# Three small differences from VectorE to GpSimd, and one exponential ahead of two casts on ScalarE, in a two-layer attention kernel on one core

## The chip, the cores and the metric

The kernel runs on one core of one Trainium2 chip. The time is the device time of that core in microseconds (us). A core has five engines that run side by side, each its own list of instructions in order: TensorE (PE in the profile; PEld is its weight load), VectorE (DVE), ScalarE (ACT), GpSimd (POOL) and SyncE (SP, which here issues every DMA). They wait for each other by semaphores only.

## The reference

Two layers of the same form stand one behind the other; `params` holds one set of weights for each, B = 256, K = 32, F0 = 40, and both layers put out 200 fields:

```python
res = inputs                                      # (256, 40, 32)
for wq, wk, wv, cw in params:
    x0_wk = inputs * wk
    x0_wv = inputs * wv
    xi_wq = res * wq
    phi = einsum('bfk,bgk->bkfg', x0_wk, xi_wq)
    alpha = softmax(phi, axis=2)                  # over f, the 40 fields
    x = alpha * transpose(x0_wv, (0, 2, 1))[:, :, :, None]
    out = einsum('bkc,cj->bjk', x.reshape(B, K, -1), cw[0])
    outs.append(out); res = out
return concatenate(outs, axis=1).sum(axis=-1)     # (256, 400)
```

For each pair (b, k) layer 0 has a 40 by 40 table, layer 1 a 40 by 200 table. The output needs the sum over k alone, so in layer 1 the sum over k is taken before the product with `cw`; layer 0's result is needed in full, since it is layer 1's `res`.

## The kernel before, in words

The 8192 pairs (b, k) are cut into 128 tiles of 128 rows (4 values of b by 32 of k). One loop over t runs on every engine, from t = -6 to 129, and each engine's `body(t, s)` is its share of the work at t. From t = 4 to 121 it is a hardware loop with two tiles per pass, so there are 59 passes; the tiles before and behind it are written out one after the other. Inside a body the stages of several tiles stand side by side:

- **Layer 0 of tile t+5, t+4, t+3.** GpSimd makes the 40x40 products and takes the maximum off (`args0(t+5)`, L614 and L618). ScalarE takes the exponential of all 1600 columns (`exp0(t+4)`, L503). VectorE sums it (`sum0_of(t+4)`, L699) and takes the reciprocal (`recip0`, L705). GpSimd multiplies by the reciprocal and by x0_wv (`weight0(t+4)`, L623 and L625). TensorE transposes the result (`l0_transpose(t+3)`, L371), ScalarE copies it out (L509), and TensorE multiplies by `cw0` (L379). ScalarE copies the result (`out_copy`, L513).
- **q of tile t+2.** VectorE multiplies layer 0's result by wq (L715); this is q. Layer 1's table is made by TensorE in bf16 from q cut into three bf16 parts (high, middle, low), and from m, the maximum that has to be taken off, in two parts. ScalarE casts q to its high part and scales q by one factor into m (`q_cast` step 0, L528 and L529). VectorE makes m (L718) and the rest r = q - high (L719). ScalarE casts m and r (`q_cast` step 1, L532 and L533), and VectorE takes the two last differences m - cast (L722) and r - cast (L723) into `q_out`. SyncE writes `q_out` to DRAM (`write_q`, L209), and reads it one body later in the order that TensorE wants (`read_q`, L215).
- **Layer 1 of tile t.** It runs in two halves (h = 0, 1) of ten chunks each. TensorE makes a chunk by two bf16 matmuls (`arg_chunk`, L310) in one of three banks of `psA`, and ScalarE takes its exponential into `E` (`exps`, L498). A chunk's matmul waits until the exponential `ARG_BACK` chunks earlier is done: four for chunk 0, two for chunk 1. So chunk 1 of a half waits for the exponential of chunk 9 of the half before.
- **Layer 1 of tiles t-1, t-2.** TensorE sums E over the fields (`sums`, L326). VectorE takes the reciprocal (L728) and cuts it into three bf16 parts (L732 to L738). TensorE spreads them over the rows (`spread`, L337: four times a tile, six matmuls each, always into the one bank `psB`), and VectorE multiplies E by `psB` (`normalise`, L743, four times a tile). Each `spread` waits until the `normalise` before it has read `psB`. TensorE sums over k (`ksum`, L352 and L357), ScalarE copies that out (L540) and SyncE stores it (L221, L224).

The order of each engine's list is written out by hand. VectorE's is: reciprocal chain, the first two L743, L718, L719, the small maximum of layer 0 (L687 to L695), L722, L723, L699, L705, the third and fourth L743, L715. ScalarE's second half of a body is: chunks 0 to 2, L532, L533, L503, chunks 3 to 8, L513, chunk 9. TensorE's second half ends with chunk 9 and `spread(t-1, 1, 1)`, and the next body begins with chunks 0 and 1. GpSimd's is: L606 (three small products), `build_v` (L597), `weight0`, `args0`. SyncE's is: the loads of the next tile (L203, L215), store of layer 0's output (L228), store of z (L221, L224), `write_q` (L209). Behind body 123 SyncE also loads the first part of `cw1`, 2441.4 KB in one DMA (L244).

Of the kernel before, what the change touches and what calls it, by code (L numbers as in the profile page):

```python
# [6 lines left out]
G = J  # L7
# [19 lines left out]
CHUNKS = FA * 2  # L27
ARG_BANK = [0, 1, 2, 0, 1, 2, 0, 1, 2, 1]
ARG_BACK = [4, 2, 4, 3, 3, 3, 3, 3, 3, 2]
Q_STEPS, Q_CASTS = 5, 4  # L30
MISC = 6
Z_DMAS = 8
FIRST, LOOP0, LOOP1, END = -6, 4, 122, TILES + 2
# [2 lines left out]
def live(T):  # L36
    return not isinstance(T, int) or 0 <= T < TILES


def pos(n):  # L40
    return not isinstance(n, int) or n > 0
# [6 lines left out]
def cin_kernel(nc, x_rows, x_units, w_rows, wv_units, cw0, cw1, ident_d, sum_f, bcast_k, sum_k, col_mask, out):  # L48
# [3 lines left out]
    with ExitStack() as ctx:  # L52
# [6 lines left out]
        def sem(name):  # L59
            return ctx.enter_context(nc.semaphore(name))  # L60
# [96 lines left out]
        misc_done = sem("misc_done")  # L157
        misc_used = sem("misc_used")
        q_steps = sem("q_steps")
        q_casts = sem("q_casts")  # L160
        ks_stored = sem("ks_stored")
        z_loaded = [sem(f"z_loaded{n}") for n in range(2)]
# [27 lines left out]
        def _(sp):  # L190
# [13 lines left out]
                                 parts[kk // KO, kk % KO]).then_inc((a_low if kk < KK // 2 else a_high)[s], 16)  # L204

            def write_q(T, s):
                sp.wait_ge(q_steps, Q_STEPS * (T + 1))
                for lo, hi, n in ((0, 5, 0), (0, 2, 5), (0, 1, 7)):
                    sp.dma_start(q_parts[s, :, n:n + hi - lo], q_out[:, s, lo:hi]).then_inc(q_stored, 16)  # L209

# [281 lines left out]
        def _(act):  # L492
# [28 lines left out]
            def q_cast(T, s, step):  # L521

                q, m, r = (qf[:, n, :] for n in range(3))
                if step == 0:
                    act.wait_ge(q_steps, Q_STEPS * T + 1)
                    if pos(T - 1):
                        act.wait_ge(q_stored, 48 * (T - 1))
                    nc.scalar.copy(q_out[:, s, 0, :], q).then_inc(q_casts, 1)  # L528
                    nc.scalar.activation(m, q, ACT.Copy, scale=amx[:, bass.ds(T, 1)]).then_inc(q_casts, 1)  # L529
                else:  # L530
                    act.wait_ge(q_steps, Q_STEPS * T + 3)
                    nc.scalar.copy(q_out[:, s, 3, :], m).then_inc(q_casts, 1)  # L532
                    nc.scalar.copy(q_out[:, s, 1, :], r).then_inc(q_casts, 1)  # L533

# [7 lines left out]
            def body(t, s):  # L542
                T = t + 3
                for h in range(2):
                    n = 2 * t + h
                    e = (2 * s + h) % 4

                    def chunks(*cs):
                        if live(t):
                            exps(n, e, cs)  # L550

                    chunks(0, 1, 2)
                    if h == 0:
                        if live(t + 2):
                            ks_copy(t + 2)
                            q_cast(t + 2, s, 0)
                        chunks(3, 4, 5)
                        if live(T):
                            chunk_copy(T, 0)
                            chunk_copy(T, 1)  # L560
                        chunks(6)
                        if live(T):
                            chunk_copy(T, 2)
                            chunk_copy(T, 3)
                        chunks(7)
                        if live(t - 2):
                            z_copy(t - 2, s)
                        chunks(8, 9)
                    else:
                        if live(t + 2):  # L570
                            q_cast(t + 2, s, 1)
                        if live(t + 4):
                            exp0(t + 4, s)
                        chunks(3, 4, 5, 6, 7, 8)
                        if live(T):
                            out_copy(T)
                        chunks(9)
# [11 lines left out]
        def _(pool):  # L589
# [19 lines left out]
            def args0(T, s):  # L609
# [7 lines left out]
                pool.wait_ge(max_step, 2 * T + 2)  # L617
                nc.gpsimd.tensor_tensor(a3, a3, m0[:].unsqueeze(2).to_broadcast((P, F, F)), ALU.subtract).then_inc(arg0_done, 1)  # L618

            def weight0(T, s):  # L620
                a3 = arg0[:, s].rearrange("p (g f) -> p g f", f=F)
                pool.wait_ge(recip0_done, T + 1)
                nc.gpsimd.tensor_tensor(a3, a3, rec0[:].unsqueeze(2).to_broadcast((P, F, F)), ALU.mult).then_inc(norm0_done, 1)  # L623
                pool.wait_ge(norm0_done, T + 1)
                nc.gpsimd.tensor_tensor(a3, a3, s0[:, s, 2].unsqueeze(1).to_broadcast((P, F, F)), ALU.mult).then_inc(y0_done, 1)  # L625

            def body(t, s):
                if live(t + 5):
                    products0(t + 5, 1 - s)
                if live(t):  # L630
                    build_v(t, s)
                if live(t + 4):
                    weight0(t + 4, s)
                if live(t + 5):
                    args0(t + 5, 1 - s)
# [19 lines left out]
        def _(dve):  # L655
            def w(n, width):
                return w_sb[:, n * F:n * F + width]
# [46 lines left out]
                    dve.wait_ge(norm0_done, T)  # L704
                v.reciprocal(rec0[:], sum0[:]).then_inc(recip0_done, 1)  # L705

            def q_stage(T, s, step):

                q, m, r = (qf[:, n, :] for n in range(3))
                at, casts = Q_STEPS * T, Q_CASTS * T  # L710
                if step == 0:
                    dve.wait_ge(misc_used, MISC * T + 5)
                    if pos(T):
                        dve.wait_ge(q_casts, casts)
                    v.tensor_tensor(q, psM[:, 0, 0:J], w(4, G), ALU.mult).then_inc(q_steps, 1)  # L715
                elif step == 1:
                    dve.wait_ge(q_casts, casts + 2)
                    v.scalar_tensor_tensor(out=m, in0=q, scalar=amn[:, bass.ds(T, 1)], in1=m, op0=ALU.mult, op1=ALU.max).then_inc(q_steps, 1)  # L718
                    v.tensor_tensor(r, q, q_out[:, s, 0, :], ALU.subtract).then_inc(q_steps, 1)  # L719
                else:  # L720
                    dve.wait_ge(q_casts, casts + 4)
                    v.tensor_tensor(q_out[:, s, 4, :], m, q_out[:, s, 3, :], ALU.subtract).then_inc(q_steps, 1)  # L722
                    v.tensor_tensor(q_out[:, s, 2, :], r, q_out[:, s, 1, :], ALU.subtract).then_inc(q_steps, 1)  # L723

            def reciprocal(t):
                rec = psS[:, 256:256 + G]
# [18 lines left out]
            def body(t, s):  # L745
                r = live(t - 1)
                if r:
                    reciprocal(t - 1)
                    normalise(t - 1, 0, 0, 2 * (1 - s))
                    normalise(t - 1, 0, 1, 2 * (1 - s))  # L750
                if live(t + 2):
                    q_stage(t + 2, s, 1)
                if live(t + 5):
                    max0(t + 5, 1 - s)
                if live(t + 2):
                    q_stage(t + 2, s, 2)
                if live(t + 4):
                    sum0_of(t + 4, s)
                    recip0(t + 4)
                if r:  # L760
                    normalise(t - 1, 1, 0, 2 * (1 - s) + 1)
                    normalise(t - 1, 1, 1, 2 * (1 - s) + 1)
                if live(t + 3):
                    q_stage(t + 3, 1 - s, 0)

            def between(t):
                if t == FIRST:
# [76 lines left out]
```

## Time and profile before

| | us |
|---|---|
| three runs | 2886.03, 2887.24, 2887.59 |
| median | 2887.24 |
| the profiled execution | 2890.7 |
| its span in the trace | 2888.9 |

| engine | busy us | share of the span |
|---|---|---|
| PE | 2699.2 | 93% |
| PEld | 2203.7 | 76% |
| DVE | 2128.0 | 74% |
| ACT | 1850.7 | 64% |
| POOL | 1866.6 | 65% |

The granted clock of TensorE is 0.98 of full speed over the span, and 1.00 in each of the stretches of 400 us from 400 to 2400 us; there PE is busy for 393.45 to 393.63 us of 400. The DMA engines are 22 to 23% busy there.

How to read it: matmuls are pipelined and the end of one is modelled, so PE's busy time overlaps itself and hides short holes. A hole is seen better in the distance from the start of one matmul to the start of the next. In the timeline each line merges instructions of one kind that follow each other: start, length, engine, line, and how many.

### The profile page before, as it was taken

The numbers are of one execution on the slowest core, as the hardware profiler recorded it, in microseconds if no ns is written. First come the engines' busy times: TensorE is split into PE (matmuls) and PEld (weight loads), VectorE is DVE, ScalarE is ACT, GpSimd is POOL, SyncE is SP. The second block draws the span as 40 slices with busy tenths as digits, with TensorE's granted clock in tenths as the row PEclk, the third lists the DMA queues.
The fourth block names the chain that finished last, engine by engine and source line by source line (L and its number), as shares of the span: only waits on it lengthen the run. The fifth ranks groups of instructions, "written<-read, shape, count | busy, mean of one in ns | idle before, by whom it ended". The sixth has DMA issues, their size and how long they took to land.

```text
span 2888.9 us, 100907 instructions
## 1 busy us (share of the span) xinstructions
PE 2699.2 (93%) x34688; PEld 2203.7 (76%) x34688; DVE 2128.0 (74%) x2578; ACT 1850.7 (64%) x4161; POOL 1866.6 (65%) x1162
## 2 busy tenths in 40 slices
PE   1599999999999999999999999999999999999769
PEld 1477877777878778777877878787777877787469
DVE  6477777787777777777777777777777777777600
ACT  1366766676666767667666767666666767676323
POOL 6677676767677676767677676767676676764000
PEclk9699999999999999999999999999999999999889
DMA  2522222222222222222222222222222222223494
GB/s 103 194 53 50 58 45 57 51 52 52 51 52 51 58 45 58 50 53 52 51 53 50 58 45 58 49 54 52 51 52 51 56 47 58 47 56 82 90 172 86
DMA packets 402070, 180.58 MB, mean 63 GB/s; under 512 B 323507, under 2 KB 400243, under 8 KB 400371
## 3 DMA queue, kind: packets, MB, share of 16 engines
q1 hardware_dynamic: 402026, 179.96, 26.8%
q8 instruction: 31, 0.51, 0.1%
q14 instruction: 13, 0.11, 0.0%
HBM read 96.39 MB, written 83.39 MB: 62 GB/s over the span
## 4 chain that ended last, share of the span: by engine, by line
PE 79%; ACT 9%; issue 4%; DMA 2%; SPq 2%; DVE 2%; POOL 1%; ACTq 0%; POOLq 0%; DVEq 0%
PE psM L379 18%; PE psS L326 16%; PE psA L310 14%; PE psZ L352 12%; PE psB L337 8%; ACT E L498 6%; PE psZ L472 3%; PE psM L371 3%; ACT y0T L509 3%; PE psZ L357 3%; PE psM L385 2%; DMA cw_sb<-cw 1%; PE psM L482 1%; SPq L252 1%; DMA out<-ks 1%
## 5 line engine op out<-in xcount | busy, mean ns | idle before, releaser
L498 ACT ACTIVATE E<-psA 128x400 f32<-128x400 f32 x2560 | 1175.3, 507 | 563.5 <-PE psA L310 549.6
L743 DVE TENSOR_TENSOR E<-E,psB 128x2000 f32<-128x2000 f32 x512 | 1138.6, 2224 | 359.8 <-PE psB L337 359.8
L623 POOL TENSOR_TENSOR arg<-arg,rec 128x1600 f32<-128x1600 f32 x128 | 368.9, 2882 | 736.0 <-DVE rec L705 736.0
L310 PE MATMUL psA<-q_st,a_diag 128*128 128x200 bf16 x5120 | 745.2, 252 | 24.3 <-ACT E L498 12.0
L379 PE MATMUL psM<-cw_sb,y0T 124*128 124x200 f32 (+1 forms) x3328 | 730.5, 340 | 0.0
L310 PEld LDWEIGHTS psA<-q_st,a_diag 128*128 128x128 bf16 x5120 | 511.0, 119 | 156.3 <-ACT E L498 65.1
L379 PEld LDWEIGHTS psM<-cw_sb,y0T 124*128 124x128 f32 (+1 forms) x3328 | 532.1, 191 | 0.2 <-ACT y0T L509 0.2
L326 PE MATMUL psS<-E,ones_f 128*32 128x200 f32 x10240 | 489.3, 336 | 0.1
L625 POOL TENSOR_TENSOR arg<-arg,s 128x1600 f32<-128x1600 f32 x128 | 469.3, 3667 | 10.0
L352 PE MATMUL psZ<-E,v_st 128*32 128x200 f32 x8192 | 396.0, 334 | 5.0 <-DVE E L743 5.0
L326 PEld LDWEIGHTS psS<-E,ones_f 128*32 128x32 f32 x10240 | 306.0, 109 | 121.1 <-issue 0.6
L618 POOL TENSOR_TENSOR arg<-arg,m 128x1600 f32<-128x1600 f32 x128 | 376.5, 2941 | 21.4 <-POOL arg L614 20.2
L614 POOL TENSOR_TENSOR arg<-s 128x1600 f32<-128x1600 f32 x128 | 380.0, 2969 | 0.1
L337 PE MATMUL psB<-r_part,bck 128*128 128x200 bf16 x3072 | 352.0, 251 | 29.1 <-DVE E L743 11.0
L337 PEld LDWEIGHTS psB<-r_part,bck 128*128 128x128 bf16 x3072 | 245.5, 98 | 133.4 <-issue 94.2
L371 PE MATMUL psM<-ident,arg 128*124 128x128 f32 (+1 forms) x1664 | 257.6, 282 | 91.7 <-POOL arg L625 71.4
L352 PEld LDWEIGHTS psZ<-E,v_st 128*32 128x32 f32 x8192 | 266.1, 110 | 88.2 <-DVE E L743 6.4
L699 DVE TENSOR_REDUCE sum<-arg 128x40 f32<-128x1600 f32 x128 | 233.0, 1821 | 101.1 <-ACT arg L503 101.1
L509 ACT COPY y0T<-psM 124x512 f32<-124x512 f32 (+1 forms) x512 | 248.5, 520 | 65.2 <-PE psM L371 65.1
L371 PEld LDWEIGHTS psM<-ident,arg 128*124 128x124 f32 (+1 forms) x1664 | 187.1, 141 | 123.2 <-issue 49.6
L597 POOL TENSOR_TENSOR v_st<-big,wv_mask 128x256 f32<-128x256 f32 (+1 forms) x512 | 220.9, 464 | 56.5 <-PE psZ L357 56.5
L728 DVE RECIPROCAL psS<-psS 128x200 f32<-128x200 f32 x128 | 181.3, 1417 | 55.1 <-PE psS L326 55.1
(52 smaller groups left out, 1876.7 us busy)
## 6 DMA issues: line engine op xcount, KB each, us to landing
q_st<-q_parts SPq DMA_DIRECT2D x256, 200.0 KB, 3.6
a_diag<-a_parts SPq DMA_DIRECT2D x2048, 5.0 KB
q_parts<-q_out SPq DMA_DIRECT2D x128, 250.0 KB, 2.0
E<-z_dram SPq DMA_DIRECT2D x16, 1000.0 KB, 12.5
q_parts<-q_out SPq DMA_DIRECT2D x128, 100.0 KB, 2.0
z_dram<-zS SPq DMA_DIRECT2D x512, 25.0 KB, 1.6
a_parts<-E SPq DMA_DIRECT2D x8, 1280.0 KB, 12.9
z_dram<-zS SPq DMA_DIRECT2D x512, 12.5 KB, 1.4
```

Source lines behind the costliest of these rows:

```text
L310: mm = nc.tensor.matmul(psA[:, bank, j * G:(j + 1) * G], a_diag[:, s, u, :, fa], q_st[:, s, u, :], start=True, stop=True)
L326: mm = nc.tensor.matmul(psS[32 * ul:32 * ul + 32, 0:G], ones_f[:, h], E[:, e, fa, ul * G:(ul + 1) * G], start=h == 0 and fa == 0, stop=h = ...
L337: mm = nc.tensor.matmul(psB[:, j * G:(j + 1) * G], bck[:, h, 2 * p + j, :], r_part[:, n, :], start=n == 0, stop=n == 2)
L352: nc.tensor.matmul(psZ[32 * fa:32 * fa + 32, a * G:(a + 1) * G], v_st[:, s, unit(h, ul), fa, :], E[:, e, fa, ul * G:(ul + 1) * G], start=h ...
L371: mm = nc.tensor.transpose(psM[0:n, bank, (c - lo) * P:(c - lo + 1) * P], arg0[:, s_of[0], c * CH0:c * CH0 + n], ident[:])
L379: mm = nc.tensor.matmul(psM[:, 0, 0:J], y0T[0:n, c, :], cw0_sb[0:n, c, :], start=i == 0, stop=i == NCH0 - 1)
L498: nc.scalar.activation(E[:, e, c // 2, (c % 2) * 2 * G:(c % 2 + 1) * 2 * G], psA[:, ARG_BANK[c], 0:2 * G], ACT.Exp).then_inc(exp_done, 1)
L614: nc.gpsimd.tensor_tensor(a3, s0[:, s, 0].unsqueeze(2).to_broadcast((P, F, F)), s0[:, s, 1].unsqueeze(1).to_broadcast((P, F, F)), ALU.mult ...
L618: nc.gpsimd.tensor_tensor(a3, a3, m0[:].unsqueeze(2).to_broadcast((P, F, F)), ALU.subtract).then_inc(arg0_done, 1)
L623: nc.gpsimd.tensor_tensor(a3, a3, rec0[:].unsqueeze(2).to_broadcast((P, F, F)), ALU.mult).then_inc(norm0_done, 1)
L625: nc.gpsimd.tensor_tensor(a3, a3, s0[:, s, 2].unsqueeze(1).to_broadcast((P, F, F)), ALU.mult).then_inc(y0_done, 1)
L743: v.tensor_tensor(x, x, psB[:, 0:2 * G].unsqueeze(1).to_broadcast((P, FA, 2 * G)), ALU.mult).then_inc(norm_done, 1)
```

## The change

The three differences of `q_stage` (L719, L722, L723) become a function of GpSimd, `q_diff`, which stands behind `build_v` and ahead of `weight0`. They count on a semaphore of their own, `q_diffs`. ScalarE's two late casts wait for L718 (VectorE) and the first difference (GpSimd). On ScalarE `exp0(t+4)` comes ahead of these two casts. `write_q` waits for the third difference. VectorE keeps L715 (`q_product`) and L718 (`q_max`); L715 now also waits for the three differences of the tile before.

```diff
-Q_STEPS, Q_CASTS = 5, 4
+Q_STEPS, Q_DIFFS, Q_CASTS = 2, 3, 4
...
             def write_q(T, s):
-                sp.wait_ge(q_steps, Q_STEPS * (T + 1))
+                sp.wait_ge(q_diffs, Q_DIFFS * (T + 1))
...
                 else:
-                    act.wait_ge(q_steps, Q_STEPS * T + 3)
+                    act.wait_ge(q_steps, Q_STEPS * T + 2)
+                    act.wait_ge(q_diffs, Q_DIFFS * T + 1)
                     nc.scalar.copy(q_out[:, s, 3, :], m).then_inc(q_casts, 1)
...
                     else:
+                        if live(t + 4):
+                            exp0(t + 4, s)
                         if live(t + 2):
                             q_cast(t + 2, s, 1)
-                        if live(t + 4):
-                            exp0(t + 4, s)
...
+            def q_diff(T, s, step):
+                q, m, r = (qf[:, n, :] for n in range(3))
+                if step == 0:
+                    pool.wait_ge(q_casts, Q_CASTS * T + 1)
+                    nc.gpsimd.tensor_tensor(r, q, q_out[:, s, 0, :], ALU.subtract).then_inc(q_diffs, 1)
+                else:
+                    pool.wait_ge(q_casts, Q_CASTS * T + 4)
+                    nc.gpsimd.tensor_tensor(q_out[:, s, 4, :], m, q_out[:, s, 3, :], ALU.subtract).then_inc(q_diffs, 1)
+                    nc.gpsimd.tensor_tensor(q_out[:, s, 2, :], r, q_out[:, s, 1, :], ALU.subtract).then_inc(q_diffs, 1)
...
                 if live(t):
                     build_v(t, s)
+                if live(t + 2):
+                    q_diff(t + 2, s, 0)
+                    q_diff(t + 2, s, 1)
                 if live(t + 4):
                     weight0(t + 4, s)
...
-            def q_stage(T, s, step):
...
-                elif step == 1:
-                    dve.wait_ge(q_casts, casts + 2)
-                    v.scalar_tensor_tensor(out=m, in0=q, scalar=amn[:, bass.ds(T, 1)], in1=m, op0=ALU.mult, op1=ALU.max).then_inc(q_steps, 1)
-                    v.tensor_tensor(r, q, q_out[:, s, 0, :], ALU.subtract).then_inc(q_steps, 1)
-                else:
-                    dve.wait_ge(q_casts, casts + 4)
-                    v.tensor_tensor(q_out[:, s, 4, :], m, q_out[:, s, 3, :], ALU.subtract).then_inc(q_steps, 1)
-                    v.tensor_tensor(q_out[:, s, 2, :], r, q_out[:, s, 1, :], ALU.subtract).then_inc(q_steps, 1)
+            def q_product(T):
...
+                    dve.wait_ge(q_casts, Q_CASTS * T)
+                    dve.wait_ge(q_diffs, Q_DIFFS * T)
+                dve.wait_ge(misc_used, MISC * T + 5)
+                v.tensor_tensor(qf[:, 0, :], psM[:, 0, 0:J], w(4, G), ALU.mult).then_inc(q_steps, 1)
...
+                dve.wait_ge(q_casts, Q_CASTS * T + 2)
+                v.scalar_tensor_tensor(out=m, in0=q, scalar=amn[:, bass.ds(T, 1)], in1=m, op0=ALU.mult, op1=ALU.max).then_inc(q_steps, 1)
...
                 if live(t + 2):
-                    q_stage(t + 2, s, 1)
+                    q_max(t + 2)
                 if live(t + 5):
                     max0(t + 5, 1 - s)
-                if live(t + 2):
-                    q_stage(t + 2, s, 2)
```

## Rows read from the trace of the kernel before

**Rows 1.** Waits, 400 to 2400 us: who waited for whom, total us, times, longest

```profile
POOL arg L623 <- DVE rec L705: 568.4, 99, 6.0
PEld psB L337 <- DVE E L743: 20.9, 99, 0.3
```

**Rows 2.** Timeline of TensorE, written-out end of a loop's first tile (start, us, engine, line)

```profile
1228.74 0.33 PEld L310 LDWEIGHTS psA<-q_st,a_diag 128*128 128x128 bf16 x4 [0.27 <-ACT E L498]
...
1237.12 0.34 PE L310 MATMUL psA<-q_st,a_diag 128*128 128x200 bf16 x2
1237.49 0.69 PE L337 MATMUL psB<-r_part,bck 128*128 128x200 bf16 x6
1238.02 0.51 PE L310 MATMUL psA<-q_st,a_diag 128*128 128x200 bf16 x4
```

**Rows 3.** The same place one tile later, where the hardware loop turns back

```profile
1257.32 0.34 PE L310 MATMUL psA<-q_st,a_diag 128*128 128x200 bf16 x2
1257.62 0.69 PE L337 MATMUL psB<-r_part,bck 128*128 128x200 bf16 x6
1258.46 0.54 PE L310 MATMUL psA<-q_st,a_diag 128*128 128x200 bf16 x4 [0.15 <-ACT E L498]
```

**Rows 4.** Timeline of VectorE in the same tile as rows 2

```profile
1230.17 0.42 DVE L718 SCALAR_TENSOR_TENSOR qf<-qf,amn 128x200 f32<-128x200 f32 x1
...
1231.84 0.36 DVE L723 TENSOR_TENSOR q_out<-qf,q_out 128x200 bf16<-128x200 f32 x1
1233.00 1.82 DVE L699 TENSOR_REDUCE sum<-arg 128x40 f32<-128x1600 f32 x1 [0.80 <-ACT arg L503]
1234.94 0.40 DVE L705 RECIPROCAL rec<-sum 128x40 f32<-128x40 f32 x1
1235.26 2.18 DVE L743 TENSOR_TENSOR E<-E,psB 128x2000 f32<-128x2000 f32 x1
```

**Rows 5.** Timeline of ScalarE in that tile

```profile
1228.18 1.91 ACT L498 ACTIVATE E<-psA 128x400 f32<-128x400 f32 x4 [0.65 <-PE psA L310]
1230.90 0.36 ACT L532 CAST q_out<-qf 128x200 bf16<-128x200 f32 x1 [0.81 <-DVE qf L719]
...
1231.43 1.54 ACT L503 ACTIVATE arg<-arg 128x1600 f32<-128x1600 f32 x1
...
1237.32 0.33 ACT L513 COPY o<-psM 128x200 f32<-128x200 f32 x1 [0.20 <-PE psM L379]
1237.54 0.51 ACT L498 ACTIVATE E<-psA 128x400 f32<-128x400 f32 x1
```

**Rows 6.** Timeline of GpSimd in that tile, and TensorE's first L371 behind it

```profile
1227.75 1.73 POOL L597 TENSOR_TENSOR v_st<-big,wv_mask 128x256 f32<-128x256 f32 x4
1235.42 2.88 POOL L623 TENSOR_TENSOR arg<-arg,rec 128x1600 f32<-128x1600 f32 x1 [5.95 <-DVE rec L705]
1238.38 3.67 POOL L625 TENSOR_TENSOR arg<-arg,s 128x1600 f32<-128x1600 f32 x1
...
1243.09 1.04 PE L371 MATMUL psM<-ident,arg 128*124 128x128 f32 x8
```

**Rows 7.** Groups of instructions by shape, 1217.84 to 1258.3 us: GpSimd's small ones

```profile
L597 POOL TENSOR_TENSOR v_st<-big,wv_mask 128x256 f32<-128x256 f32 x4 | 2.5, 624 | 0.0
...
L606 POOL TENSOR_TENSOR s<-big,w_sb 128x120 f32<-128x120 f32 x2 | 0.9, 445 | 0.0
```

**Rows 8.** Timeline near the start: the same L719 as above, beside work of GpSimd

```profile
125.40 3.00 POOL L614 TENSOR_TENSOR arg<-s 128x1600 f32<-128x1600 f32 x1
...
125.58 3.04 DVE L719 TENSOR_TENSOR qf<-qf,q_out 128x200 f32<-128x200 f32 x1
```

**Rows 9.** Timeline near the start, ScalarE: layer 0's exponential behind the casts

```profile
115.01 1.54 ACT L503 ACTIVATE arg<-arg 128x1600 f32<-128x1600 f32 x1
```

**Rows 10.** Timeline near the end: SyncE's load of cw1, and TensorE waiting behind it

```profile
2635.79 0.36 SPq L244 DMA_DIRECT2D big<-cw  x1
...
2662.19 0.54 PE L310 MATMUL psA<-q_st,a_diag 128*128 128x200 bf16 x4 [1.84 <-DMA q_st<-q_parts]
```

More of the change, by code:

```diff
@@ L159, in cin_kernel @@
         q_steps = sem("q_steps")
+        q_diffs = sem("q_diffs")
         q_casts = sem("q_casts")
@@ L705, in recip0, with q_max @@
                 v.reciprocal(rec0[:], sum0[:]).then_inc(recip0_done, 1)
-            def q_stage(T, s, step):
[L709 to L715, printed above, removed]
-                elif step == 1:
-                    dve.wait_ge(q_casts, casts + 2)
-                    v.scalar_tensor_tensor(out=m, in0=q, scalar=amn[:, bass.ds(T, 1)], in1=m, op0=ALU.mult, op1=ALU.max).then_inc(q_steps, 1)
-                    v.tensor_tensor(r, q, q_out[:, s, 0, :], ALU.subtract).then_inc(q_steps, 1)
-                else:
-                    dve.wait_ge(q_casts, casts + 4)
-                    v.tensor_tensor(q_out[:, s, 4, :], m, q_out[:, s, 3, :], ALU.subtract).then_inc(q_steps, 1)
-                    v.tensor_tensor(q_out[:, s, 2, :], r, q_out[:, s, 1, :], ALU.subtract).then_inc(q_steps, 1)
+            def q_product(T):
+                if pos(T):
+                    dve.wait_ge(q_casts, Q_CASTS * T)
+                    dve.wait_ge(q_diffs, Q_DIFFS * T)
+                dve.wait_ge(misc_used, MISC * T + 5)
+                v.tensor_tensor(qf[:, 0, :], psM[:, 0, 0:J], w(4, G), ALU.mult).then_inc(q_steps, 1)
+            def q_max(T):
+                q, m = qf[:, 0, :], qf[:, 1, :]
+                dve.wait_ge(q_casts, Q_CASTS * T + 2)
+                v.scalar_tensor_tensor(out=m, in0=q, scalar=amn[:, bass.ds(T, 1)], in1=m, op0=ALU.mult, op1=ALU.max).then_inc(q_steps, 1)
             def reciprocal(t):
@@ L763, in body @@
                 if live(t + 3):
-                    q_stage(t + 3, 1 - s, 0)
+                    q_product(t + 3)
             def between(t):
```

## The prediction

> **What bounds the kernel now.** I read the page first: PE is busy for 93% of the span, and for over 98% in the middle; the other engines stand at 64 to 74%. So only what takes a hole out of TensorE's row can pay. The waits came next. The large ones, GpSimd 568 us for VectorE's L705, are idle time of an engine that bounds nothing. A small one stands on TensorE: the weights of `spread` (L337) wait for VectorE's L743 once in each of the 99 tiles, 20.9 us in all [rows 1]. This is the place that the change can reach, so I read it in the timeline, by distances from start to start.
>
> In a tile that is not at the loop's edge, chunk 9's two matmuls start at 1237.12 and L337 at 1237.49 [rows 2]. Six matmuls of this size, L337's own, take 1238.02 - 1237.49 = 0.53 us, so one takes 0.088 and the two of chunk 9 end at 1237.295. The hole is 0.195 us. VectorE's third L743 ends at 1235.26 + 2.18 = 1237.44 [rows 4], just ahead of L337: that is what ends the hole. One tile later the distance is 1257.62 - 1257.32 = 0.30 us, a hole of 0.12 [rows 3]; chunk 0 behind it starts 0.84 us after L337 and not 0.53, another hole of 0.31 us that only the tile at the loop's edge has. I read 50 more tiles from 300 to 2400 us in this way. The two kinds alternate through all of them, with first holes of 0.19 to 0.21 and 0.11 to 0.12 us, so the two tiles shown stand for the 59 passes.
>
> The third L743 is late because it stands behind L705, that behind L699, and that behind ScalarE's exponential L503, which ends at 1231.43 + 1.54 = 1232.97 [rows 4, 5]. L503 stands behind the casts, whose first waits 0.81 us for VectorE's L719 [rows 5].
>
> **The change part by part.** All times are those of the tile of rows 2, with TensorE held where it is.
>
> *The exponential first.* ScalarE's four L498 end at 1228.18 + 1.91 = 1230.09 [rows 5]. L503 waits for nothing that late: its input comes from GpSimd, which is done with it before L597 starts at 1227.75 [rows 6]. So it starts at about 1230.05 in place of 1231.43, 1.38 us earlier, and ends at 1231.59. The two casts follow at the 0.26 us that each takes from start to start (1230.90 to 1231.43 is two of them), and end near 1232.15. The next chunks needed ScalarE only behind 1232.97, so this costs nothing there.
>
> *Three differences less on VectorE.* They are 0.36 us each [rows 4]. The one ahead of the small maximum and the two behind it go, so VectorE is free at about 1231.3 and waits for L503. L699 runs from 1231.63 to 1233.45, L705 to about 1233.97, and the third L743 starts at 1233.9 in place of 1235.26 and ends near 1236.1. TensorE wants `psB` at 1237.295. The hole is gone with 1.2 us to spare.
>
> *Three differences more on GpSimd.* The trace has none of this shape there. The nearest are 120 columns in 0.445 us and 256 in 0.624 us [rows 7], between which 200 columns come to 0.56 us. Below, they can't be quicker than VectorE's 0.36 us; above, one with an eighth of L625's columns can't take more than L625's 3.67 us [rows 6]. I take 0.56, the row of the nearest size, 1.7 us a tile. The first needs only the high cast, done ten us before, and runs behind L597, by 1230.1 at the latest. The other two wait for the casts: 1232.2 to 1233.35. GpSimd idles from 1229.48 to 1235.42 for L705 [rows 6], and that cover is still open: `weight0` can now start at 1234.05, so 0.7 us are spare. Queued behind the waiting differences are `weight0` and `args0`; TensorE needs the first for L371 at 1243.09, and L625 ended at 1242.05 [rows 6], so they had 1.04 us to spare and get 1.4 more.
>
> Work of GpSimd can hold VectorE. The same L719 that takes 0.36 us took 3.04 us near the start, from 125.58 to 128.62, while GpSimd's L614 ran from 125.40 to 128.40 [rows 8]. The Trainium skill, SBUF — State Buffer, "Who interferes with whom", says why: a VectorE instruction with both inputs in SBUF and a GpSimd one that reads SBUF shut each other out for a whole instruction. This rule speaks against moving work to GpSimd. What is left of that kind on VectorE is L718 and the small L695. L718 starts at 1230.17 [rows 4], behind the first difference, and the late two start behind 1232.2, where only L699 and L705 run. If the late ones should hold up L699 or L705 for their whole 1.15 us, the third L743 would end at 1237.25, still ahead of TensorE. So I put this at nothing, and at most at 0.05 us a tile.
>
> *What TensorE gets back.* Behind L337 stand chunk 0 and chunk 1, and chunk 1 waits for chunk 9's exponential. That one starts at 1237.54, where chunk 9's matmuls (to 1237.46) and L513 let it, and ends at 1238.05 [rows 2, 5]; none of this moves. In the half before, the exponential of a chunk 9 ended at 1228.18 + 0.51 = 1228.69 and the waiting weights went at 1228.74 [rows 2, 5], 0.05 us behind, and the matmul up to 0.04 behind that. So chunk 1 can't start before 1238.12, give or take 0.02. It starts now at 1238.02 + 0.175 = 1238.195. Of the hole of 0.195 us only 0.065 to 0.07 come back; the rest turns into a wait for ScalarE. In the tile at the edge chunk 1 starts at 1258.46 + 0.175 = 1258.635, and chunk 9's exponential, as much behind its matmul as in the other tile, ends near 1258.25. There the whole 0.115 can come back, if the hole at the edge moves along with L337. A pass gives 0.18 us; bounds are 0.05 (the edge hole stays put) and 0.31 (both holes whole). 59 passes: 10.6 us. The five written-out tiles of the same kind (t = 1 to 3, 122, 123) give 0.07 each, 0.3 us.
>
> *Start.* L503 is on the chain of waits of the first two tiles that fill the pipeline, behind the two casts: L503 at 115.01 [rows 9] goes 0.52 us forward, and so does the next. I count 1.0 us; the bounds are 0, where a DMA ends last, and 2.
>
> *End.* `write_q` waits for L723, which ended at 1232.20 [rows 4], and will wait for GpSimd's third difference at 1233.35 plus a wait, 1.2 to 1.3 us later. In the middle SyncE has nothing behind it for 5 us. Behind body 123 it has: the load of cw1 is issued right behind it, at 2635.79, and TensorE waits 1.84 us at 2662.19 for a DMA queued behind that load [rows 10]. All of the delay goes into the time there: 1.3 us lost, bounds 0 and 2.
>
> Sum: 10.6 + 0.3 + 1.0 - 1.3 = 10.6 us saved. The profiled execution took 2890.7 us, so it would be 2880.1; it lies 3.5 us above the median 2887.24, and the forecast for the median is 2876.6.
>
> The Trainium skill, GPSIMD Engine Reference, "Engine selection", would leave elementwise work on VectorE, as GpSimd is about twice as slow with two inputs. That would make the three 0.72 us each, an estimate from VectorE's 0.36. Its two late ones would end at 1233.65, still ahead of 1234.05: the sum is the same by it.
>
> **The rivals.**
>
> *The edge hole does not move (2884).* If what ends the hole of 0.31 us at the loop's edge is tied to the exponential that ends 0.2 us ahead of it, the edge tile gives nothing and a pass gives 0.05 to 0.07. For it: the profile names L498 as that chunk's releaser [rows 3]. Against it: chunk 0 needs the exponential of chunk 7, not of 9. 59 x 0.06 = 3.5 us, less the small terms: 2883.7.
>
> *Both holes come back whole (2868).* If chunk 9's exponential, or its hand-over, turns out earlier by the 0.13 us that I leave as a new wait: 59 x 0.31 = 18.3 us, 2868.9. For it: VectorE's load falls. Against it: the distance from matmul to exponential was no shorter in any tile.
>
> *GpSimd takes over (slower).* The place is the pair of late differences ahead of `weight0`. If they take longer than the idle time and the 1.04 us ahead of L371, TensorE's L371 is late in each tile, and the whole pipeline takes that time. The point is 1232.2 + 2d = 1235.42 + 1.04, d = 2.1 us each. At 2.5 us each it is 0.8 us by 122 tiles, +98 us: 2985. For it: mixed bf16 and f32 inputs that no row of GpSimd shows, within the bound of 3.67. Against: all its rows grow with the columns, and d would be four times what they give.
>
> *The change does not reach TensorE (2888).* If L699 does not start earlier, because L503's input or VectorE is later than I read, nothing comes back and the late load at the end costs its 1.3 us: 2888.5. The 5.95 us that GpSimd waits ahead of L623 [rows 6] speak against it, as all inputs are long there.
>
> **How the numbers follow.** 0.52 for the forecast, whose own range is 2872 to 2881; 0.22 for the edge hole; 0.12 for both holes; 0.06 for no effect; 0.08 for GpSimd. About 0.2%, 5.8 us, is what a measurement of this kernel can tell from no change. Faster by more: most of the forecast, both holes, a little of the edge case, 0.63. Within: most of the edge case, no effect, the forecast's weak end, 0.29. Slower: 0.08. The range goes from 2867 (both holes and a good start) to 2888.5 (no effect), and leaves GpSimd out.
>
> **What would show it.** L503 should start right behind the L498 of chunk 2, and L705 end 1.3 us earlier against TensorE. The wait of L337 for L743, 20.9 us in the stretch of rows 1, should be gone, and a wait of L310 for L498 stand in its place in every second tile. L623 should start 1.3 us earlier, the differences take about 0.56 us. A pass of two tiles should be 0.18 us shorter. TensorE's wait at the second L310 near 2662 should grow by 1.3 us. It is wrong if L337 still waits for VectorE, if the pass is as long as before though the wait has gone, or if L371 waits for GpSimd.

## The result and the profile after

| | before | after |
|---|---|---|
| median of the runs, us | 2887.41 | 2871.74 |
| lowest to highest | 2886.03 to 2889.97 | 2871.11 to 2873.01 |
| the profiled execution | 2890.7 | 2873.0 |
| its span | 2888.9 | 2871.2 |

The ratio is 0.9945, with a 95% interval from 0.9928 to 0.9962: 15.7 us less, where 10.6 were forecast. The time lies in the range given, and just below the likeliest case's own range of 2872 to 2881. Lines have moved in the changed kernel: L310 is L311, L337 is L338, L379 is L380, L385 is L386, L498 is L499, L503 is L504, L699 is L714, L705 is L720, L743 is L754, L623 is L635, and the three differences are L626, L629 and L630. The experiments below were measured beside the kernel before anew: its median was 2889.05 us beside e1 to e4 and 2890.32 beside e5 to e9, and each ratio is against the one beside it. So a difference in us between runs of different groups is good to some 3 us, and smaller ones rest on the traces.

The waits of the changed kernel in the same stretch as [rows 1] (total us, times, longest):

```profile
ACT E L499 <- PE psA L311: 471.5, 596, 1.6
...
POOL q_out L629 <- ACT q_out L535: 318.2, 99, 3.3
...
POOL arg L635 <- DVE rec L720: 73.3, 99, 0.8
...
PEld psA L311 <- ACT E L499: 44.4, 199, 0.3
```

`spread`'s wait for VectorE, 20.9 us in [rows 1], is gone; no line of that name is left. The weights of L311 now wait for ScalarE 199 times, twice a tile: at both chunk 1s.

The end of a tile in the changed kernel, all engines (start, length, engine, line):

```profile
1216.10 0.57 POOL L626 TENSOR_TENSOR qf<-qf,q_out 128x200 f32<-128x200 f32 x1
...
1217.82 1.55 ACT L504 ACTIVATE arg<-arg 128x1600 f32<-128x1600 f32 x1
...
1219.40 1.82 DVE L714 TENSOR_REDUCE sum<-arg 128x40 f32<-128x1600 f32 x1 [0.23 <-ACT arg L504]
...
1219.94 0.57 POOL L629 TENSOR_TENSOR q_out<-qf,q_out 128x200 bf16<-128x200 f32 x1 [3.27 <-ACT q_out L535]
...
1221.66 2.18 DVE L754 TENSOR_TENSOR E<-E,psB 128x2000 f32<-128x2000 f32 x1
1221.82 2.88 POOL L635 TENSOR_TENSOR arg<-arg,rec 128x1600 f32<-128x1600 f32 x1 [0.79 <-DVE rec L720]
...
1224.97 0.34 PE L311 MATMUL psA<-q_st,a_diag 128*128 128x200 bf16 x2
...
1225.14 0.68 PE L338 MATMUL psB<-r_part,bck 128*128 128x200 bf16 x6
...
1225.66 0.66 PE L311 MATMUL psA<-q_st,a_diag 128*128 128x200 bf16 x4
...
1225.95 0.16 PEld L311 LDWEIGHTS psA<-q_st,a_diag 128*128 128x128 bf16 x2 [0.17 <-ACT E L499]
...
1226.16 0.53 PE L386 MATMUL psM<-o,ones_k 128*128 128x200 f32 x2
```

This is the tile of [rows 2], which is not at the loop's edge. Against [rows 2] and [rows 3], L338 starts 0.17 us behind chunk 9, which is the length of chunk 9's two matmuls: the first hole is closed. The third L754 ends at 1223.84, 1.3 us ahead. Chunks 0 and 1 start at 1225.66, and from there to L386 it is 0.50 us where four matmuls take 0.35: 0.15 us of waiting between chunk 0 and chunk 1. GpSimd's differences take 0.57 us, and L635 still waits 0.79 us for VectorE, so the differences delay nothing.

What I did not forecast: this is every tile. I took the distance from chunk 9 to chunk 9 for 124 tiles. Before, it alternates between about 20.20 and 20.45 us (20.50 in every fifth of the long ones); after, it is 20.13 to 20.16 in both kinds. The hole of 0.31 us at the loop's edge [rows 3] has gone altogether. The edge one tile behind the one shown, in the changed kernel:

```profile
1245.10 0.34 PE L311 MATMUL psA<-q_st,a_diag 128*128 128x200 bf16 x2
1245.27 0.68 PE L338 MATMUL psB<-r_part,bck 128*128 128x200 bf16 x6
1245.78 0.66 PE L311 MATMUL psA<-q_st,a_diag 128*128 128x200 bf16 x4
```

Chunk 0 stands 0.51 us behind L338, where six matmuls take 0.53 and [rows 3] had 0.84.

The sum over the profiled executions goes by the chunk 9 of tile 1 and that of tile 125. First the kernel before, then the changed one:

```profile
159.41 0.34 PE L310 MATMUL psA<-q_st,a_diag 128*128 128x200 bf16 x2
...
2659.50 0.34 PE L310 MATMUL psA<-q_st,a_diag 128*128 128x200 bf16 x2
```

```profile
157.63 0.34 PE L311 MATMUL psA<-q_st,a_diag 128*128 128x200 bf16 x2
...
2634.69 0.34 PE L311 MATMUL psA<-q_st,a_diag 128*128 128x200 bf16 x2
```

Up to tile 1 the changed kernel gains 1.8 us. From there to tile 125 it takes 2477.06 in place of 2500.09, a gain of 23.0. Behind it, it takes 238.3 in place of 231.2 (profiled time less the start), a loss of 7.1. That is 17.7 us between the profiled executions, and 15.7 between the medians.

### The profile page after: what moved, and what is told of

It is laid out like the page before. It is cut to its first block, busy times and chain, and to the rows that moved or that the text cites. A ratio compares the mean times of both kernels' runs of the same rounds, so it can differ in the third digit from the quotient of the medians.

```text
span 2871.2 us, 101271 instructions
## 1 busy us (share of the span) xinstructions
PE 2693.7 (94%) x34688; PEld 2212.9 (77%) x34688; DVE 2012.6 (70%) x2194; ACT 1836.0 (64%) x4161; POOL 2072.0 (72%) x1546
## 4 chain that ended last, share of the span: by engine, by line
PE 80%; ACT 8%; issue 4%; DMA 2%; SPq 2%; DVE 2%; POOL 1%; ACTq 0%; POOLq 0%; DVEq 0%
PE psM L380 18%; PE psS L327 16%; PE psA L311 14%; PE psZ L353 12%; PE psB L338 7%; ACT E L499 5%; PE psZ L473 3%; ACT y0T L510 3%; PE psM L372 3%; PE psZ L358 3%; PE psM L386 2%; PE psM L483 1%; DMA cw_sb<-cw 1%; SPq L253 1%; SPq L204 1%
## 5 line engine op out<-in xcount | busy, mean ns | idle before, releaser
L499 ACT ACTIVATE E<-psA 128x400 f32<-128x400 f32 x2560 | 1175.8, 507 | 641.1 <-PE psA L311 626.7
L754 DVE TENSOR_TENSOR E<-E,psB 128x2000 f32<-128x2000 f32 x512 | 1138.5, 2224 | 522.8 <-PE psB L338 522.8
L311 PE MATMUL psA<-q_st,a_diag 128*128 128x200 bf16 x5120 | 763.4, 252 | 15.3 <-DMA q_st<-q_parts 4.3
L380 PE MATMUL psM<-cw_sb,y0T 124*128 124x200 f32 (+1 forms) x3328 | 730.7, 340 | 0.0
L311 PEld LDWEIGHTS psA<-q_st,a_diag 128*128 128x128 bf16 x5120 | 512.8, 119 | 155.4 <-ACT E L499 63.6
L380 PEld LDWEIGHTS psM<-cw_sb,y0T 124*128 124x128 f32 (+1 forms) x3328 | 532.5, 191 | 0.3 <-ACT y0T L510 0.2
L635 POOL TENSOR_TENSOR arg<-arg,rec 128x1600 f32<-128x1600 f32 x128 | 368.9, 2882 | 99.5 <-DVE rec L720 99.5
L338 PE MATMUL psB<-r_part,bck 128*128 128x200 bf16 x3072 | 351.6, 251 | 26.6 <-DVE E L754 10.6
L629 POOL TENSOR_TENSOR q_out<-qf,q_out 128x200 bf16<-128x200 f32 x128 | 73.2, 572 | 413.9 <-ACT q_out L535 413.9
L338 PEld LDWEIGHTS psB<-r_part,bck 128*128 128x128 bf16 x3072 | 254.3, 98 | 107.4 <-issue 92.5
L714 DVE TENSOR_REDUCE sum<-arg 128x40 f32<-128x1600 f32 x128 | 232.9, 1820 | 33.4 <-ACT arg L504 33.3
```

The lines of the kernel that those rows point to most:

```text
L311: mm = nc.tensor.matmul(psA[:, bank, j * G:(j + 1) * G], a_diag[:, s, u, :, fa], q_st[:, s, u, :], start=True, stop=True)
L338: mm = nc.tensor.matmul(psB[:, j * G:(j + 1) * G], bck[:, h, 2 * p + j, :], r_part[:, n, :], start=n == 0, stop=n == 2)
L380: mm = nc.tensor.matmul(psM[:, 0, 0:J], y0T[0:n, c, :], cw0_sb[0:n, c, :], start=i == 0, stop=i == NCH0 - 1)
L499: nc.scalar.activation(E[:, e, c // 2, (c % 2) * 2 * G:(c % 2 + 1) * 2 * G], psA[:, ARG_BANK[c], 0:2 * G], ACT.Exp).then_inc(exp_done, 1)
L754: v.tensor_tensor(x, x, psB[:, 0:2 * G].unsqueeze(1).to_broadcast((P, FA, 2 * G)), ALU.mult).then_inc(norm_done, 1)
```

## The experiments

Two questions were open: why the edge hole went, and what the change loses at the end. A third was which half of the change pays. Theory A said: TensorE's list needs time for the turn of the loop, and that time is hidden only if the list was released early enough at the wait ahead of it, L337's. Theory B: it goes as soon as L337 does not wait. Theory C: it went because another engine's list became shorter.

### One half of the change at a time

`e1_exp_first`, on the kernel before:

```diff
+                        if live(t + 4):
+                            exp0(t + 4, s)
                         if live(t + 2):
                             q_cast(t + 2, s, 1)
-                        if live(t + 4):
-                            exp0(t + 4, s)
```

> Only ScalarE's order changes: layer 0's exponential stands ahead of the two late casts, the three differences stay on VectorE. The exponential starts 1.4 us earlier, but the two late differences now wait for casts that come after it and still stand ahead of the sum, so the third E multiply should end only about 0.17 us earlier than before. Theory A (a hole at the hardware loop's edge exists because TensorE's list has no lead there: it has just waited for VectorE): the first hole goes from 0.20/0.12 us to about 0, the edge hole of 0.31 stays mostly, since there is no lead to speak of: 0.05 us in the even tile, 0.12 to 0.2 in the edge tile, about 2876 to 2879. Theory B (any end of the wait for VectorE removes the edge hole in full): period 20.14 in both kinds of tile, 21 us, about 2867 to 2870.

`e2_diffs_only` is the changed kernel with this hunk undone.

> Only the differences move to GpSimd, the casts stay ahead of layer 0's exponential. The exponential starts about 0.27 us earlier, the sum right behind it, so the third E multiply ends about 0.27 us earlier than before. Theory A: first holes near 0, edge hole smaller than 0.31 by no more than the small lead of 0.1 us: 2876 to 2879. Theory B: edge hole gone, 2867 to 2870.

Measured: `e1_exp_first` 2870.31 us (ratio 0.9933, 0.9913 to 0.9953), `e2_diffs_only` 2876.99 (0.9954, 0.9938 to 0.9970). ScalarE's order alone gives no less than the whole change (0.9945), and the differences on GpSimd alone give most of it. The two do not add up, since either makes the third E multiply end ahead of TensorE. By its time `e1_exp_first` came out next to where theory B had put it. But the third E multiply ended 0.39 us earlier against TensorE than before, and not the 0.17 expected, so this run doesn't tell A from B; the edge holes further down do.

### Four tiles per pass

`e3_four_tiles_per_pass`, on the kernel before:

```diff
-FIRST, LOOP0, LOOP1, END = -6, 4, 122, TILES + 2
+FIRST, LOOP0, LOOP1, END = -6, 4, 120, TILES + 2
...
-            with engine.Fori(LOOP0 // 2, LOOP1 // 2) as pair:
-                for s in range(2):
-                    body(pair * 2 + s, s)
+            with engine.Fori(LOOP0 // 4, LOOP1 // 4) as quad:
+                for i in range(4):
+                    body(quad * 4 + i, i % 2)
```

> The kernel before with four tiles per pass of the hardware loop in place of two: 29 passes for tiles 4 to 119, the rest written out. Nothing else changes. If the hole of 0.31 us belongs to the loop's edge (theories A and B), half of the edges go: 30 times 0.25 us (20.45 against 20.20 us a tile) is 7.5 us, about 2880. If it belongs to the odd tiles whatever the loop, no change, 2887.

Measured: 3024.94 us (1.0465, 1.0444 to 1.0486), 136 us slower. The expectation missed by far, and yet the place is confirmed: the tiles inside a pass have no hole ahead of chunk 0, and the one at the edge has a hole of 3.8 us. Timeline of TensorE in that run, and its page's DMA queues:

```profile
1053.97 0.34 PE L310 MATMUL psA<-q_st,a_diag 128*128 128x200 bf16 x2
1054.25 0.69 PE L337 MATMUL psB<-r_part,bck 128*128 128x200 bf16 x6
1058.57 0.69 PE L310 MATMUL psA<-q_st,a_diag 128*128 128x200 bf16 x3 [3.63 <-issue]
```

```profile
q8 instruction: 320, 5.24, 0.7%
q14 instruction: 159, 1.30, 0.2%
```

The kernel before has 31 and 13 packets on these two queues, and none of them between 300 and 2550 us. In one pass of this run, 1054 to 1141.2 us, there are 10 and 5. So the longer loop's instructions are fetched anew in each pass, which the loop of two tiles does not do. The 136 us over 29 passes are 4.7 us each. The hole is 3.8 of them; behind it TensorE's granted clock is 0.62 from 1060 to 1066 us, and the 40 `sums` matmuls there take 3.56 us in place of 1.90.

### The lead taken back

`e4_after_held`, on the changed kernel, ahead of layer 0's sum:

```diff
                 dve.wait_ge(exp0_done, T + 1)
+                v.tensor_reduce(hold0[:, 0:30], arg0[:, s, 0:1200].rearrange("p (g f) -> p g f", f=F), AX.X, ALU.add)
                 v.tensor_reduce(sum0[:], arg0[:, s].rearrange("p (g f) -> p g f", f=F), AX.X, ALU.add).then_inc(sum0_done, 1)
```

> The changed kernel with one more reduction of 1200 columns (about 1.4 us, its result unused) on VectorE ahead of layer 0's sum, so that the third E multiply ends about as late as before, 0.1 us behind the end of chunk 9's matmuls. Everything else is the changed kernel. Theory A: the first hole comes back at about 0.13 us (in place of chunk 1's wait of 0.15, so that costs nothing by itself) and the edge hole of 0.31 us comes back: 59 times 0.31 is 18 us, about 2889. Theory C (the edge hole went because VectorE or ScalarE have less to do in their own lists at the edge, or since the q differences left VectorE): it stays away, 2872.

Measured: 2885.26 us (0.9983, 0.9973 to 0.9992), 13.5 us slower than the changed kernel (by the periods below, 59 times 0.19, the loop's part is 11). It is less than the 17 expected by theory A, since the held multiply ends 0.07 us ahead of chunk 9's matmuls, where I had it 0.1 us behind: the first hole, 0.12 us at the edge before, does not come back. Theory C falls: the lists are the changed kernel's, with one VectorE instruction more, and the edge hole is back at 0.30 us. Theory B falls too: in the edge tile L339 (L337 before) does not wait at all, and the hole is there. Timeline of that run at the edge:

```profile
1050.89 2.18 DVE L756 TENSOR_TENSOR E<-E,psB 128x2000 f32<-128x2000 f32 x1
...
1052.97 0.34 PE L312 MATMUL psA<-q_st,a_diag 128*128 128x200 bf16 x2
...
1053.15 0.68 PE L339 MATMUL psB<-r_part,bck 128*128 128x200 bf16 x6
...
1053.97 0.28 PE L312 MATMUL psA<-q_st,a_diag 128*128 128x200 bf16 x1
```

The same place in `e1_exp_first`:

```profile
1043.47 2.18 DVE L743 TENSOR_TENSOR E<-E,psB 128x2000 f32<-128x2000 f32 x1
...
1045.81 0.34 PE L310 MATMUL psA<-q_st,a_diag 128*128 128x200 bf16 x2
1045.99 0.68 PE L337 MATMUL psB<-r_part,bck 128*128 128x200 bf16 x6
1046.56 0.61 PE L310 MATMUL psA<-q_st,a_diag 128*128 128x200 bf16 x4
```

Take the lead as the time from the end of the third E multiply to the end of chunk 9's matmuls (their start plus 0.175), and the edge hole as the distance from `spread` to chunk 0 less its 0.525. Each value is from the edge tiles between 1000 and 1170 us of one profiled execution:

| kernel | lead, us | first hole | edge hole | period of the two tiles |
|---|---|---|---|---|
| before | -0.06 | 0.12 | 0.31 to 0.36 | 20.20, 20.45 |
| after, held (e4) | 0.07 | 0.00 | 0.30 to 0.34 | 20.14, 20.33 |
| differences only (e2) | 0.13 | 0.00 | 0.23 | 20.14, 20.25 |
| exponential first (e1) | 0.33 | 0.00 | 0.05 to 0.11 | 20.14, 20.14 |
| after | 1.38 | 0.00 | 0.00 | 20.14, 20.14 |

The hole is about 0.37 us less the lead, once the lead is positive. In the kernel before the lead is negative, L337 itself starts 0.12 us late, and both holes together make 0.43. Counted from the end of the third E multiply, chunk 0 of the edge tile starts 0.89 to 0.95 us later in each of the first four kernels, whatever the lead. In the even tiles of the first three it is 0.58.

That is theory A, and the trace names the turn. The records of TensorE's list at the loop's own line (L178 before, L179 after), which the timeline leaves out, show it (durations in ns, then the start in us). First VectorE's third E multiply ahead of the edge of [rows 3]; then the turn there; then the branch of the four-tile loop at the edge shown above:

```profile
1255.38 2.18 DVE L743 TENSOR_TENSOR E<-E,psB 128x2000 f32<-128x2000 f32 x1
```

```profile
L178 PEldq ALU_OP  x1: 32/32/32, 1257.6 to 1257.6; - x1
L178 PEldq COMPARE_BRANCH  x1: 208/208/208, 1257.7 to 1257.7; - x1
```

```profile
L178 PEldq COMPARE_BRANCH  x1: 3685/3685/3685, 1054.4 to 1054.4; - x1
```

The multiply ends at 1257.56. The first instruction of the turn starts 0.07 us later, and chunk 0 starts 0.83 us behind that, at 1258.46, with the branch and the semaphore waits of the next tile in between. These two distances are the same, to 0.06 us, at the edges of e4, e2 and e1: the list comes to the turn as soon as L337's wait is released, and no sooner. In the loop of four tiles the branch alone takes 3.69 us, which is the hole of 3.8. The same branch in the changed kernel, at the edge shown above:

```profile
L179 PEldq COMPARE_BRANCH  x1: 215/215/215, 1244.5 to 1244.5; - x1
```

The turn is no shorter there. But the list reaches the branch 0.6 us before chunk 9's matmuls start and 1.3 us ahead of chunk 0, so the matmuls already handed out cover it. In `e1_exp_first` the hole left is under the 0.15 us that chunk 1 waits for ScalarE anyway, so a lead of 0.33 does as well as 1.38. This is why moving the differences added nothing.

### The wait that was left

`e5_ksum_between`, on the changed kernel:

```diff
-                    chunks(0, 1)
+                    chunks(0)
                     if h == 0 and live(t + 2):
                         l0_ksum(t + 2)
-                    chunks(2)
+                    chunks(1, 2)
```

> The changed kernel with TensorE's small layer 0 sum over k (L386, two matmuls, 0.35 us) between chunk 0 and chunk 1 in place of behind chunk 1. In the changed kernel chunk 1 waits 0.15 us in every tile for the exponential of the chunk 9 before it. If that wait is what is left there, 0.35 us of work covers it: the tile goes from 20.14 to 19.99 us, 19 us less, 2853. If another releaser (the weights' order, the bank) stands behind it, the same 0.15 us appears behind L386: 2872. If the shorter tile takes the edge's lead away, up to 0.3 us come back in every second tile: 2853 + 18.

Measured: 2849.37 us (0.9857, 0.9841 to 0.9874), 22.4 us under the changed kernel. The tile takes 19.98 us in both kinds of tile, 0.16 less than in the changed kernel, which is 20 of these us. So the wait of chunk 1 for chunk 9's exponential, which took the place of most of the first hole, was real, and was the whole wait at this place.

### The end

`e6_cw1_behind_loads`, on the changed kernel:

```diff
                     read_q(t + 1, 1 - s)
+                if isinstance(t, int) and t == TILES - 4:
+                    sp.wait_ge(small0, TILES)
+                    load_cw1(0, 25)
...
-                if t == TILES - 5:
-                    sp.wait_ge(small0, TILES)
-                    load_cw1(0, 25)
```

> The changed kernel with the first load of cw1 (2441 KB) issued one body later, behind that body's loads for the next tile in place of ahead of them. Theory: TensorE's wait of 2.9 us for q near the end, in the changed kernel longer than before, comes from these loads standing behind the big one, and the lower granted clock of the stretch after it (0.75 against 0.91 before) comes from that wait. Then the wait goes and the clock stays up: 2.9 us, 0.3 us and some 3 to 4 us of matmuls, 6 to 7 us less, about 2865. Rival: the transfer of cw1 costs the same wherever it stands, and another tile waits for it as long: 2872. Rival: the clock falls in any case since TensorE waits for VectorE in these last tiles: only 3 us less, 2869.

Measured: 2867.09 us (0.9924, 0.9906 to 0.9942), its four runs from 2863.57 to 2870.90, so 1 to 8 us under the changed kernel. The changed kernel at this place, answering to [rows 10], and then the same place of this run:

```profile
2634.69 0.34 PE L311 MATMUL psA<-q_st,a_diag 128*128 128x200 bf16 x2
...
2638.29 0.86 PE L311 MATMUL psA<-q_st,a_diag 128*128 128x200 bf16 x4 [2.74 <-DMA q_st<-q_parts]
```

```profile
2634.87 0.34 PE L311 MATMUL psA<-q_st,a_diag 128*128 128x200 bf16 x2
...
2635.56 0.66 PE L311 MATMUL psA<-q_st,a_diag 128*128 128x200 bf16 x4
```

The wait behind the big load went from this place; it had grown from 1.84 to 2.74 us with the change. But it came back as another, ten us later:

```profile
2644.10 0.32 ACT L520 COPY ks<-psM 4x200 f32<-4x200 f32 x1 [6.80 <-DMA out<-ks]
...
2645.48 1.30 PE L311 MATMUL psA<-q_st,a_diag 128*128 128x200 bf16 x6 [3.05 <-ACT E L499]
```

SyncE now issues `out<-ks`, the store of layer 0's output, right behind the big load. ScalarE waits 6.80 us for that store, and TensorE 3.05 us for ScalarE. So the rival that another wait takes its place held. What the run gained stands elsewhere, in TensorE's longest wait of all, for layer 1's sums out of DRAM ahead of the last product. It is 22.3 us before (at L482), and in the changed kernel and in this run:

```profile
PE psM L483 <- DMA arg<-z_dram: 22.9, 1, 22.9
```

```profile
PE psM L483 <- DMA arg<-z_dram: 15.8, 1, 15.8
```

Those 7.1 us are most of the 9.4 between the two profiled executions. Why the load's new place shortens that wait is open. And since the run moved the wait and did not remove it, it does not decide the theory on the clock. These are the engines' busy times and TensorE's granted clock (the third number from the end) in the 20 us that hold this wait and the 20 behind it: before, after, and this run.

```profile
2660.00:2680.00 20.00, 14.91 (x221) 10.45 (x218) 12.41 (x14) 9.04 (x24) 1.72 (x4) 0.91 0.40 96
2680.00:2700.00 20.00, 16.18 (x228) 10.83 (x227) 12.30 (x10) 9.53 (x24) 1.72 (x4) 0.91 0.18 34
```

```profile
2635.00:2655.00 20.00, 14.26 (x167) 9.43 (x168) 10.22 (x10) 8.25 (x21) 3.33 (x7) 0.75 0.38 83
2655.00:2675.00 20.00, 16.36 (x221) 10.95 (x216) 11.84 (x9) 9.07 (x21) 1.72 (x4) 0.84 0.24 55
```

```profile
2635.00:2655.00 20.00, 15.88 (x221) 11.01 (x218) 10.48 (x11) 8.25 (x22) 3.37 (x7) 0.83 0.40 112
2655.00:2675.00 20.00, 16.16 (x227) 11.01 (x224) 12.08 (x10) 9.32 (x22) 1.71 (x4) 0.91 0.20 36
```

The granted clock falls in this part of all three, from the upper of its two levels (1.00 here, 2.4 GHz) part of the time to the lower (0.50, 1.2 GHz), in tiles in which TensorE waits for VectorE's reciprocal and E multiply. How long differs: the 40 `sums` matmuls, 1.90 us at the upper level, take 2.13 and 3.05 us in two of these tiles before, 2.50, 3.49 and 3.42 us in three after, and 2.89, 3.56 and 3.46 us with the load moved. In the changed kernel the group between the second and the third of these takes 1.91 us, so the clock came back and fell again with no DMA wait between. So the lower clock is no result of the wait for the load alone. Of the 7.1 us lost at the end, 0.9 is the longer wait for q, 0.6 the longer wait for layer 1's sums, 2.3 is in these matmuls (seven such groups: 17.03 us in all after, 14.70 before), and 1.3 is in the last product (from the first L483 to the end 123.3 us; before, from the first L482, 122.0). TensorE's other waits in this part are the same in both, 22.0 and 21.9 us. The 2 us left, and why the clock stays low for longer after than before, are open.

### Both orders again, with TensorE faster

`e8_all_three` is the changed kernel with the edits of e5 and e6, and this one, for the chunk 1 of the second half:

```diff
                         l0_ksum(t + 2)
+                    if h == 1 and live(T):
+                        l0_product(T, 5, 6)
                     chunks(1, 2)
...
-                            l0_product(T, 5, 7)
+                            l0_product(T, 6, 7)
```

> The changed kernel with L386 between chunks 0 and 1, one of layer 0's products (L380, 0.35 us) between chunks 0 and 1 of the second half, where chunk 1 waits 0.26 us for an exponential in the same way, and the load of cw1 behind the loads. If the waits are covered: 0.15 and 0.26 us a tile by 122 tiles are 50 us, with 6 us at the end 2816. If VectorE's chain or ScalarE becomes the limit after the first of them: about 2845.

`e9_same_diffs_on_vectore` has the same three edits on `e1_exp_first`.

> As the run with all three edits, but with the three differences on VectorE (only the exponential goes ahead of the casts). Theory: taking the differences off VectorE gives nothing as long as the third E multiply ends ahead of TensorE; here its margin, 0.25 to 0.33 us in the kernel with the exponential alone moved, shrinks by the 0.15 us by which TensorE comes earlier, so the edge hole comes partly back in every second tile (0.1 to 0.15 us, 6 to 9 us): 5 to 12 us slower than with the differences on GpSimd. Rival: no difference, within 3 us of each other.

Measured: `e8_all_three` 2831.93 us (0.9797, 0.9774 to 0.9820), the fastest of all and 40 us under the changed kernel; the expectation's 2816 was not reached: a tile takes 19.84 us in place of the 19.73 of full cover, with 0.07 us of a new hole behind the two L380 left of the group that gave one away, where the next chunk's weights wait for an exponential. The last 0.04 us are open. `e9_same_diffs_on_vectore` 2854.86 (0.9876, 0.9859 to 0.9893), 23 us slower, where 5 to 12 were expected. Its pass at the edge:

```profile
1037.60 2.18 DVE L745 TENSOR_TENSOR E<-E,psB 128x2000 f32<-128x2000 f32 x1
...
1039.73 0.34 PE L310 MATMUL psA<-q_st,a_diag 128*128 128x200 bf16 x2
1039.90 0.68 PE L337 MATMUL psB<-r_part,bck 128*128 128x200 bf16 x6
1040.68 0.36 PE L310 MATMUL psA<-q_st,a_diag 128*128 128x200 bf16 x2
```

The third E multiply ends at 1039.78, a lead of 0.125 us, and the edge hole is 1040.68 - 1039.90 - 0.525 = 0.255 us. Both values fit the table above, from which they were not made. The pass of two tiles takes 40.02 us against 39.68, and 59 times 0.34 is 20 of the 23 us. I had taken the lead for 0.15 us shorter than in e1; it is 0.20 shorter, probably as two waits were covered in that tile and not one. So the differences' move to GpSimd is worth nothing by itself behind the new order, and 23 us once TensorE's other waits are covered.

## Why the prediction was right, and where it was not

The direction, the place and the chain to it came out as forecast. L503 moved forward, the third E multiply ended 1.3 us ahead of TensorE, L337's wait for VectorE vanished, and chunk 1 took over a wait for ScalarE of 0.15 us where I had put 0.13. GpSimd's 200 columns took 0.57 us, forecast 0.56, and hid in its idle time; that is 1.6 times VectorE's 0.36, so the estimate of 0.72 us, by a factor of two, was too high here. The written-off case on the other side, GpSimd as the limit, never came near. The sum was a third too small, and it had two terms wrong that partly cancel: that the time lies in the range is in part luck. Had the end cost the 1.3 us forecast for it, the median would have been some 5.8 us lower, near 2866, below the range's 2867.

- **The loop, forecast 10.6 + 0.3 us, measured 23.0.** The term for the even tile was right: 20.20 to 20.14. The term for the tile at the edge failed. No row of the turn itself had been read, so the 0.31 us had no cause in the sum. I let the edge hole move along with L337, and gave the tile 0.115 us; it gave 0.31. The alternative that I weighed, that the hole stays put, goes the wrong way as well. What the runs showed is a third case: the list's turn starts when L337's wait is released, and the hole shrinks by the lead of that release, from 0.31 at -0.06 us to nothing at 1.38. L498, which [rows 3] name as chunk 0's releaser, was not it. (Chunk 0 needs the exponential of chunk 6, four back, and not of chunk 7, as I wrote; the argument stays the same.) Chunk 1 then waits its 0.15 us there too, so a pass gains 0.37 us and not 0.18. The bound I gave for a pass, 0.31, was too low for the same reason: it counted only the two first holes.
- **The start, forecast 1.0 us, measured 1.8.** L503 moved forward as forecast, but a part of the gain is TensorE's clock: there it comes up from its lower level, and the four L379 of tile 0's first groups take 1.59 and 1.25 us before, 1.27 and 0.86 us after (0.86 is the length at the upper level). I had no term for it. How much is L503's own is open: in `e1_exp_first`, with the same order on ScalarE, chunk 9 of tile 1 starts at 159.79, later than before.
- **The end, forecast -1.3 us, measured -7.1.** The wait behind the load of cw1 grew by 0.9 us, so that step held, a little over-sized. Its sum left out the clock: I counted the end as a fixed time behind that wait, though the granted clock of that part was below 1.00 already in the kernel before, and work there does not take a fixed time.

The rival with both holes whole, 2868.9, came nearer to the loop's time by number than by mechanism: the new wait on chunk 1 stood as forecast. The rule of the Trainium skill on the shared port of VectorE and GpSimd (SBUF — State Buffer, "Who interferes with whom") was put at nothing here. In the changed kernel the late differences ran beside L714, a reduction with one input, at 1219.94 to 1221.04; L714 took 1.82 us as it did before [rows 4]. L734 (L718 before), which has two inputs in SBUF, ran at 1218.02, clear of all three, and took 0.42 us as before. The trace agrees.

## What to carry to other kernels

A wait of a few tenths of a us just ahead of a hardware loop's turn costs more than its own length: the turn's own time comes behind it uncovered. So look at the holes ahead of and behind the turn as one, and ask how early the last wait before the turn is released. When a wait goes, look for what waits next at the same place, and put work that is ready between the two; here one matmul pair moved by one place gave more than the change. And sum the end of a program by its own clock, not as a constant.

## What was not expected of the hardware

- TensorE's list took 0.83 us from the first instruction of the loop's turn to the first matmul behind it, 0.21 of them the branch. With leads of 0.07 to 0.33 us this showed as a hole of about 0.37 us less the lead; at 1.38 it showed as none.
- A loop of twice the length, four tiles, left a hole of 3.8 us at each turn and had 320 packets on an instruction queue in place of 31; the branch record was 3.69 us long in place of 0.21. Fewer turns were worth 7.5 us at most by the old hole, and cost 136.
